# Delta-rule attention in a decoder layer: products of two stacked heads on 64 rows, state and update in one product

**Trace summary.** One profiled execution on the slowest core, in us unless ns is written; L12 is line 12 of the kernel. 1 busy time (PEld: TensorE's weight loads), 2 busy tenths in 40 slices (PEclk: granted clock), 3 DMA queues, 4 the chain that ended last, 5 costly groups with the idle time before them and its releaser, 6 DMA issues.

```text
span 150.4 us, 4611 instructions; the slowest of 8 cores (144.4 to 150.4 us)
## 1 busy us (share of the span) xinstructions
PE 112.2 (75%) x2052; PEld 77.6 (52%) x2055; DVE 81.8 (54%) x144; ACT 51.8 (34%) x114; POOL 19.9 (13%) x19
## 2 busy tenths in 40 slices
PE   6567994999970045795455599479999999999970
PEld 2146664744460034584445457346744556878840
DVE  0066035899936999999000059953176287543021
ACT  3010699589166404585021107215004103011300
POOL 0000000000799980000000000000020100000002
PEclk9996899599997555555555555955999999999998
DMA  3999980003858920000000058999200000000001
GB/s 61 232 270 309 323 326 28 7 13 16 125 73 278 276 79 4 4 4 4 4 4 4 0 166 222 272 219 352 90 0 0 0 0 0 4 2 0 0 0 35
DMA packets 8654, 14.32 MB, mean 95 GB/s; under 512 B 641, under 2 KB 6331, under 8 KB 8507
## 3 DMA queue, kind: packets, MB, share of 16 engines
q1 hardware_dynamic: 8203, 13.66, 32.8%
q10 hardware_dynamic: 432, 0.38, 1.2%
HBM read 13.87 MB, written 0.16 MB: 93 GB/s over the span
## 4 chain that ended last, share of the span: by engine, by line
PE 53%; issue 20%; DVE 15%; DMA 7%; ACT 1%; POOL 1%; SPq 1%; POOLq 0%; DVEq 0%
PE bank L608 17%; PE bank L591 9%; PE bank L791 7%; PE bank L601 7%; DMA qvb<-in_qvb 7%; PE bank L623 3%; PE bank L769 3%; DVE two L1117 3%; DVE two L1110 1%; PE bank L639 1%; PE bank L780 1%; DVE tt L1111 1%; PE bank L733 1%; PE bank L725 1%; DVE bc_b L1251 1%
## 5 line engine op out<-in xcount | busy, mean ns | idle before, releaser
L601 PE MATMUL bank<-zeros 128*128 128x512 bf16 x112 | 28.2, 404 | 4.3 <-issue 3.1
L1078 DVE TENSOR_TENSOR_SCAN hst_all<-decay,hst_all 128x1024 f32<-128x1024 f32 x8 | 22.3, 2806 | 1.8 <-ACT decay L880 1.5
L608 PE MATMUL bank<-vkp,tiles 32*32 32x32 f32 (+1 forms) x768 | 13.2, 215 | 13.0 <-issue 12.0
L601 PEld LDWEIGHTS bank<-zeros 128*128 128x128 bf16 x115 | 11.6, 103 | 18.1 <-issue 5.8
L608 PEld LDWEIGHTS bank<-vkp,tiles 32*32 32x32 f32 x768 | 11.9, 138 | 14.2 <-issue 12.5
L880 ACT ACTIVATE decay<-delta,neg_a 128x255 f32<-128x255 f32 x32 | 13.5, 495 | 13.4 <-DVE hst_all L1078 12.0
L591 PE MATMUL bank<-hst_all,const 128*128 128x256 f32 x32 | 14.7, 622 | 0.0
L453 DVE TENSOR_TENSOR hst_all<-du,bc_b 128x1024 f32<-128x1024 f32 x4 | 4.9, 1216 | 16.6 <-PE bank L591 16.6
L523 POOL TENSOR_SCALAR ln_r<-ln_mv 128x1 f32<-128x1 f32 (+1 forms) x3 | 0.7, 222 | 89.3 <-DVEq L1041 89.3
L769 PE MATMUL bank<-w,x3T 128*128 128x352 f32 x36 | 11.8, 464 | 0.0
L453 POOL TENSOR_TENSOR hst_all<-du,bc_b 128x1024 f32<-128x1024 f32 x4 | 11.7, 2953 | 0.1
(11 more groups left out here) (138 smaller groups left out, 143.3 us busy)
## 6 DMA issues: line engine op xcount, KB each, us to landing
w<-in_w SPq DMA_DIRECT2D x3, 1056.0 KB, 16.1
bc_b<-scr_x SPq DMA_DIRECT2D x4, 512.0 KB, 11.7
w<-in_w SPq DMA_DIRECT2D x1, 1664.0 KB, 16.8
b<-in_b SPq DMA_DIRECT2D x1, 1584.0 KB, 9.5
w<-in_w SPq DMA_DIRECT2D x1, 1536.0 KB, 20.2
bc_c<-scr_x SPq DMA_DIRECT2D x4, 256.0 KB, 12.4
qvb<-in_qvb SPq DMA_DIRECT2D x1, 768.0 KB, 10.4
late<-in_late SPq DMA_DIRECT2D x1, 528.0 KB, 10.7
```

The costliest lines, as they stand in the source:

```text
L601: pe.matmul(bank[IDLE_BANK][:, 0:IDLE_N], zeros[:, 0:P], zeros[:, :], start=True, stop=True)
L608: mm = pe.matmul(o[r, at], w.rearrange("p g n -> p (g n)"), moving[r], start=start, stop=stop, skip_group_check=True)
L1078: dve.tensor_tensor_scan(h, flat(decay[i % 2][:, :, :, :]), h, 0.0, ALU.mult, ALU.add).then_inc(s_scan, 1)
```

**Starting point.**

- median of 3 runs: 151.71 us (150.63 to 152.32)
- profiled execution: 152.16 us
- its span on the slowest core: 150.4 us (cores 144.4 to 150.4)
- TensorE busy, weight loads busy: 112.2 us (75%), 77.6 us (52%)
- VectorE, ScalarE, GpSimd busy: 81.8, 51.8, 19.9 us
- chain of waits: TensorE, issue, VectorE, DMA: 53%, 20%, 15%, 7% of the span
- largest line of the chain: L608, the small products: 17%

**Computes.**

```python
def step(S, inp):                                  # over 256 times, per head
    qt, kt, vt, bt = inp
    v_pred = einsum('bhk,bhkv->bhv', kt, S)
    delta = (vt - v_pred) * bt[..., None]
    S = S + kt[..., None] * delta[:, :, None, :]
    return S, einsum('bhk,bhkv->bhv', qt, S)
...
q, k = l2n(q), l2n(k);  q = q * dh ** (-0.5)
o = delta_rule(q, k, silu(x @ Wv), sigmoid(x @ Wb))
o = o * rsqrt(mean(o * o, axis=-1) + EPS) * o_norm_weight
x = layernorm(x + o @ Wo)
x = layernorm(x + ssm(ctx, z=x));  x = layernorm(x + moe(x))
```

**Change tried.** Two heads' keys and times are stacked: stationary tiles of 64 rows hold, for two heads, 32 rows of state (I - G for the next state, the corrected Q for the output) beside 32 rows of time (K for the state, P for the output), and the moving operand holds the state above U in the same way. So one product of 64 rows gives a chunk's next state, and one its output; H and the base are no longer made by themselves. The identity and Q are put into the bank of GQ by one product of 128x128 on 256 columns for every four chunks, and the products of G and of the corrected Q accumulate on them. ScalarE makes the time rows of the tiles ("times", four wide copies), VectorE adds the state rows ("top", four operations for every four chunks in place of three for every eight), and the work goes in quarters of four chunks. The sum of squares of O is a reduction on VectorE rather than a product; the output is normalised and multiplied by Wo in two halves of 128 rows. Products write to the neighbouring block of 32 rows (`t ^ swap`). The number of small products goes from 864 (P, UW, GQ and base 128 each, H 120, S 112, O 120) to 632 (P, UW, GQ and O 128 each, S 120), as the code has them.

```diff
-FILL = {("k", 0): 9, ("P0", 0): 8, ("dt", 0): 8, ("UW0", 0): 38, ("ms", 0): 2, ("wo", 0): 9, ("yT", 0): 26, ("x3T", 0): 12, ("score", 0): 3}
-PARTS = 4
+FILL = {("k", 0): 9, ("P0", 0): 8, ("dt", 0): 8, ("UW0", 0): 38, ("wo1", 0): 9, ("yT", 0): 26, ("x3T", 0): 12, ("score", 0): 3}
...
+    times = op("act", "times", 0, 4.2, [a])
+    wos = op("act", "wos", 0, .7, [times])
     tile_t = op("act", "tile_t", 0, 1.3, [s])
-    uw, w_, u_, gq, h_ = [], [], [], [], []
-    def parts(name, count, us, after, takes, ins):
-        key = op("pe", name, 0, us, after, takes=takes, ins=ins)
-        for i in range(1, count):
-            key = op("pe", name, i, us, [key], ins=ins)
-        return key
-    for c in range(2):
-        uw.append(parts(f"UW{c}", PARTS, .48, [tile_t, a, vt, *uw], [f"UW{c}"], 32))
-    for c in range(2):
-        w_.append(op("dve", f"UW{c}", 0, .7, [uw[c], *w_]))
-        u_.append(op("act", f"UW{c}", 0, .4, [w_[c], *u_], frees=[f"UW{c}"]))
-        p = parts(f"GQ{c}", PARTS, .48, [w_[c], *gq], [f"GQ{c}"], 32)
-        gq.append(op("dve", f"GQ{c}", 0, 1.3, [p], frees=[f"GQ{c}"]))
-        h_.append(parts(f"H{c}", PARTS, .48, [u_[c], *h_], [f"H{c}"], 32))
-    tile_u = op("act", "tile_u", 0, 1.3, [u_[1]])
-    s = op("act", "H0", 0, .2, [h_[0]])
-    tile_s, base, o = [], [], []
-    for c in range(1, NREC + 1):
-        p = op("pe", f"S{c}", 0, .35, [s, gq[c // CH], h_[c // CH]], ins=16)
-        s = op("act", f"S{c}", 0, .2, [p], frees=[f"H{c // CH}"] * (c in (CH - 1, NREC)))
-        if c in (CH - 1, NREC):
-            tile_s.append(op("act", f"tile_s{c // CH}", 0, .85, [s, h_[c // CH]]))
-    for c in range(4):
-        base.append(parts(f"base{c}", PARTS // 2, .48, [tile_u, *base], ["O"] * (c == 0), 32))
-    for c in range(2):
-        o.append(parts(f"O{c}", PARTS, .48, [base[3], tile_s[c], gq[1], *o], [], 32))
-    o = op("act", "O1", 0, 1.1, [o[1]], frees=["O"])
-    ms = op("pe", "ms", 0, 1.0, [o], takes=["ms"])
-    ms = op("act", "ms", 0, 2.6, [ms], frees=["ms"])
-    on = op("dve", "on", 0, .8, [ms])
-    wo = op("pe", "wo", 0, 1.8, [on], takes=["wo"], ins=8)
-    ln = op("dve", "ln", 0, 1.9, [wo], frees=["wo"])
-    ln = op("pool", "ln", 0, .6, [ln])
+    uw, tw, gq, top, copy, step, out = [], [], [], [], [], [], []
+    for q in range(NQ):
+        uw.append(op("pe", f"UW{q}", 0, 1.1, [tile_t, a, vt, *uw[-1:]], takes=[f"R{q}"], ins=66))
+        tw.append(op("dve", f"UW{q}", 0, .42, [uw[q], *tw[-1:]]))
+        gq.append(op("pe", f"GQ{q}", 0, 1.7, [tw[q], *gq[-1:]], takes=[f"GQ{q}"], ins=64))
+        top.append(op("dve", f"top{q}", 0, 1.65, [gq[q], *top[-1:]], frees=[f"GQ{q}"]))
+    for c in range(NC):
+        q = c // CQ
+        copy.append(op("act", f"mv{c}", 0, .22, [tw[q], times, *step[-1:], *copy[-1:]], frees=[f"R{q}"] * (c % CQ == CQ - 1)))
+        if c < NC - 1:
+            step.append(op("pe", f"S{c}", 0, .35, [copy[c], top[q], tw[(c + 1) // CQ]], ins=16))
+    done = []
+    for q in range(NQ):
+        for part in range(2):
+            out.append(op("pe", f"O{q}", part, .55, [copy[CQ * q + 2 * part + 1], top[q], *out[-1:]], takes=[f"O{q // 2}"] * (q % 2 == 0 and part == 0), ins=32))
+        if q % 2:
+            j = q // 2
+            a = op("act", f"osq{j}", 0, .45, [out[-1]])
+            a = op("dve", f"osum{j}", 0, .4, [a])
+            a = op("act", f"ors{j}", 0, .5, [a])
+            d = op("dve", f"on{j}", 0, .9, [a], frees=[f"O{j}"])
+            p = op("pe", f"wo{j}", 0, .9, [d, wos], takes=[f"wo{j}"], ins=8)
+            done.append(op("dve", f"ln{j}", 0, .9, [p, *done[-1:]], frees=[f"wo{j}"]))
+            if j:
+                tables = op("act", "silu", 0, 1.3, [a])
...
-            def products(o, at, k, half, c, moving, start, stop):
+            def products(o, at, stationary, moving, swap, start=True):
                 for t in range(NT):
-                    r = slice(TP * t, TP * t + TP)
-                    w = hcg[r, half, c, :, :] if k == TILE_K else tiles[k][r, c // CH, half, c % CH, :, :]
-                    mm = pe.matmul(o[r, at], w.rearrange("p g n -> p (g n)"), moving[r], start=start, stop=stop, skip_group_check=True)
+                    r, to = slice(TP * t, TP * t + TP), TP * (t ^ swap)
+                    mm = pe.matmul(o[to:to + TP, at], stationary[r].rearrange("p g n -> p (g n)"), moving[r],
+                                   start=start, stop=True, skip_group_check=True)
+                return mm
+            def stacked(out_at, kind, c):
+                for half in range(2):
+                    for odd in range(2):
+                        for two_ in range(2):
+                            r = slice(2 * TP * two_, 2 * TP * two_ + 2 * TP)
+                            to = TP * (2 * two_ + (odd ^ 1 if kind == 0 else odd))
+                            mm = pe.matmul(out_at(half, odd, slice(to, to + TP)),
+                                           steps[r, odd, place(half, c), kind, :, :].rearrange("p g n -> p (g n)"),
+                                           mv[r, 2 * half + odd, c, :], start=True, stop=True, skip_group_check=True)
...
+                    q = int(name[2])
+                    pe.wait_ge(s_kc, NQ)
+                    o = fill(f"R{q}")
+                    if q == 0:
+                        pe.matmul(o[:, 0:4 * CQ * DH].rearrange("p (s c n) -> p s c n", s=4, c=CQ)[:, :, 0, :], zeros[:, 0:P],
+                                  zeros[:, 0:4 * DH], start=True, stop=True)
+                    blocks = o[:, :].rearrange("p (b n) -> p b n", n=DH)
+                    for half in range(2):
+                        for c in range(CQ):
+                            m = 2 * CQ * q + CQ * half + c
+                            for t in range(NT):
+                                r = slice(TP * t, TP * t + TP)
+                                at, w_at = CQ * (2 * half + t % 2) + c, 4 * CQ + CQ * half + c
+                                mm = pe.matmul(blocks[r, at:w_at + 1:w_at - at, :], tile_t[r, m, :, :].rearrange("p g n -> p (g n)"),
+                                               vkp[r, m, 0:2 * C], start=True, stop=True, skip_group_check=True)
+                    filled(f"R{q}", mm)
...
+                    pe.wait_ge(s_tile_w, q + 1)
+                    eq = ekq[:, 2 * CQ * q:2 * CQ * q + 2 * CQ, :].rearrange("p m (k n) -> p m k n", k=3)[:, :, 0:3:2, :]
+                    pe.matmul(o[:, 0:4 * CQ * C].rearrange("p (m k n) -> p m k n", k=2, n=C), ident, eq, start=True, stop=True)
+                    for j in range(2 * CQ):
+                        m = 2 * CQ * q + j
+                        mm = products(o, slice(2 * C * j, 2 * C * j + 2 * C), tile_w[:, m, :, :], vkp[:, m, C:W3], 1, False)
...
+                    stacked(lambda half, odd, r: nxt[r, 2 * half + odd, (c + 1) % CQ, :], 0, c).then_inc(s_rec, 1)
...
-                        mm = products(o, slice(at, at + C), TILE_KT, half, c, hcn(k_uv[:, :])[:, half, c, :],
-                                      half == 0 and c % CH == 0, False)
...
-                        products(o, slice(at, at + C), TILE_U, half, c, vkp[:, half, c, 2 * C:W3], half == 0 and c == 0, False)
...
+                    for c in range(CQ * q + 2 * part, CQ * q + 2 * part + 2):
+                        mm = stacked(lambda half, odd, r: o[r, half, c % CH, :], 1, c)
...
+                if name == "times":
+                    act.wait_ge(s_kc, NQ)
+                    for odd in range(2):
+                        for g in range(HT):
+                            act.activation(steps[:, odd, :, :, g, :], vkp[:, :, C:W3].rearrange("p m (k n) -> p m k n", k=2), ACT.Copy,
+                                           scale=time_mask[:, HT * odd + g:HT * odd + g + 1]).then_inc(s_times, 1)
+                if name == "wos":
+                    act.wait_ge(s_late, 16)
+                    act.activation(wo, wo, ACT.Copy, scale=onorm[:, 0:1]).then_inc(s_wos, 1)
...
+                if name[:2] == "mv":
+                    c = int(name[2:])
+                    key = f"R{c // CQ}"
+                    o = take(key)[:, 0:4 * CQ * DH].rearrange("p (s c n) -> p s c n", s=4, c=CQ)[:, :, c % CQ, :]
+                    act.wait_ge(s_tile_w, c // CQ + 1)
+                    if c:
+                        act.wait_ge(s_rec, c)
+                    act.activation(mv[:, :, c, :], o, ACT.Copy).then_inc(s_mv, 1)
...
+                if name[:3] == "top":
+                    q = int(name[3])
+                    o = take(f"GQ{q}")[:, 0:4 * CQ * C].rearrange("p (m k n) -> p m k n", k=2, n=C)
+                    if q == 0:
+                        dve.wait_ge(s_times, 2 * HT)
+                    for odd in range(2):
+                        for g in range(HT):
+                            to = steps[:, odd, 2 * CQ * q:2 * CQ * q + 2 * CQ, :, g, :]
+                            note(dve.scalar_tensor_tensor(out=to, in0=o, scalar=state_mask[:, HT * odd + g:HT * odd + g + 1],
```

(183 more changed lines are left out.)

140 lines of the change are left out of this document (52 added, 88 removed).

**Effect.** Change in run time: -6.4%.

| | before | changed |
|---|---|---|
| median of 4 runs, same chip | 152.01 us (150.63 to 153.97) | 141.94 us (141.84 to 142.60) |
| span of the profiled execution, slowest core | 150.4 us | 139.5 us |
| TensorE busy | 112.2 us | 109.0 us |
| VectorE busy | 81.8 us | 84.0 us |
| ScalarE busy | 51.8 us | 50.5 us |

The ratio of the times is 0.9363 (95% interval 0.9278 to 0.9448): 10 us faster. TensorE is busy for almost as long as before, so the gain isn't to be seen in its busy time.

What follows compares the result with a forecast made beforehand. The prediction took TensorE between the solve and the output of attention to be bound by arrival of instructions. Its sum was 151.7 - 14.8 (fewer records) + 2 (VectorE) - 2 (split normalisation and Wo), about 137 us, range 130 to 145 us.

Steps and rivals of the forecast that it cites:

- the likeliest case: Whole kernel: 137 us instead of 151.7 us, faster by over 1% with chance 0.94.
- The mechanism: Between solve and output of attention, TensorE is bound by arrival of its instructions, not arithmetic: 32 ns a record.
- fewer instructions for TensorE: Solve to output of attention: 464 fewer records at 32 ns save 14.8 us; O ends near 80 instead of 95.6 us.
- VectorE's idle time: VectorE idled 16.6 us for TensorE's sum of states; shorter attention code should bring those sums forward.
- The four wide products: In attention, products placing the identity and Q: few records added, mostly falling into TensorE's pauses.
- VectorE's added work: About 5 us more on VectorE's nearly full line (finer "top" operations, sums of squares, two transposes); some 2 us lost.
- the split normalisation: With split Wo and one product for the sum of squares less, returns about 2 us.
- (end): Everything after the transposes of the gated output, 35.7 us, was to stay.
- The way to the other side: State chain: 15 steps alternating with ScalarE's decays at 2.3 us, S lasting 35 us: 154 us; slower by over 1%: 0.03.

**Why the prediction was right, and where its sum was off.**

The forecast was 137 us with 130 to 145 us as its range, faster with a chance of 0.94. The kernel took 141.94 us against 152.01 us, 4.9 us more than the likeliest case. The mechanism held; two terms were missing from the sum, and two others were mis-sized.

**The main cause: fewer instructions for TensorE.** The forecast said that between the solve and the output of attention TensorE waits for its instructions, and that 464 fewer records (1472 before, 1008 after) are worth 32 ns each, 14.8 us. From the first product behind the solve to the last of the output the trace has 52.5 us before and 38.0 us after, in the median of the eight cores: 14.5 us. In that stretch TensorE stood in issue, waiting for nothing that the profile shows, for 19.9 us before and 5.1 us after, in the median: 14.8 us less, as much as the stretch itself gained. With 464 records of idle 32x32 products put back into the changed kernel, which nobody waits for, that stretch took 49.7 us, 11.7 us more, and the kernel 155.11 us, where the kernel before took 153.22 us on the same chip: its gain was gone. About the same amount of TensorE's time (6.4 us against some 7 us) put back as 16 wide products cost only 3.4 us of the stretch (4.1 to 4.2 us on the two cores whose granted clock stayed near 0.6; in the median they raised it from 0.57 to 0.69), and the kernel took 145.92 us. So it is the number of instructions that was paid for, and only in part the time of the products. The instruction queue shows it directly: 16 packets in all, 0.26 MB, before; 12 packets, 0.20 MB, after; 16 again with the records put back. And the pauses end with these packets. In the kernel before, all 64 pauses of more than 1 us in issue in that stretch, over the eight cores, end 1.2 to 1.6 us after such a packet has landed, and the packets between 50 and 84 us start 3.8 us apart in the median, about the 4.05 us that the forecast gave a block of records.

That 14.8 us came so near to 14.5 us is in part luck: put back, a record cost 25 ns, not 32 ns. No run says where the 2.8 us between 11.7 and 14.5 us come from.

The Trainium skill, in Advanced Engine Details and Errata, section ISA Cache, says that the instruction cache has lines of 16 KB with 256 instructions each. The trace agrees: 0.26 MB in 16 packets is 16 KB a packet, and the blocks between two pauses are some 127 product records with as many weight loads, about 254 instructions. The 464 records removed and their weight loads are 928 instructions, 3.6 such blocks, and four packets are gone.

**VectorE's idle time was a symptom.** The forecast expected the 16.6 us in which VectorE stood for a sum to be won back by sums that come forward, but behind the shorter attention. That order of cause and effect held: with the sums placed early in the kernel before, and all its products kept, VectorE finished the SSM at 89.3 us, then stood 16.6 us for the output of attention instead, and the kernel took 152.75 us against 153.22 us. Behind the shorter attention VectorE's line now holds the gated output: between the last product of the output and the gated output it is busy for 11.41 of 14.04 us on the slowest core (before: 9.35 of 17.97 us), and TensorE waits 2.79 us there for VectorE's states before the last sums.

**The four wide products cost nothing.** The forecast put them mostly into the pauses. Without them the stretch took 38.3 us against 38.0 us, and the kernel 142.90 us, while TensorE stood in issue for 9.3 us and not 5.1 us: the pauses grew by what the products had filled.

**The stretch behind attention, mis-sized.** The forecast took off 2 us for VectorE's added work (about 5 us; the code's durations add up to 6.0 us) and gave 2 us back for the split normalisation. From the last product of the output to the gated SSM output the trace has 16.6 us before and 14.8 us after: 1.8 us less, not zero. Neither term was measured alone, and the split normalisation need not be the cause: with only the sums of states put earlier in the kernel before, the same stretch took 14.4 us. VectorE's busy time rose by 2.2 us, from 81.8 to 84.0 us.

**What the sum left out: idle products that no longer fit.** The sum has no term for a wait between the gated output and its transposes. Before, 26 idle products ended 0.6 us behind the gated output; now the gated output is ready 1.6 us after the last sum of states begins, not 5.3 us, and the transposes wait 4.3 us for the same 26. With 6 idle products the wait was 0.2 us, the mean granted clock between 101 and 136 us was 0.95 to 1.00 on the eight cores (0.96 to 1.00 with 26, between 103 and 138 us), and the kernel took 139.84 us. The term is the 3.7 us by which the wait grew.

**What the sum left out: a later solve.** The sum has no term ahead of the solve. In the new order the projection of v stands ahead of the last quarter of P (keys against keys and queries) on TensorE, and the solve, which needs all of P, begins at 28.4 us, not 26.4 us. That is 2.0 us in this execution; in the four later kernels with v in the same place it began at 29.6 to 30.1 us. Putting v behind P (with the 6 idle products) brought the solve to 26.1 us, but the kernel still took 139.21 us, since ScalarE, which takes v ahead of the SSM's inputs, then came later to these, and the first scan waited 4.0 us for its inputs, not 1.2 us. So the loss isn't won back by this order alone; whether another order of ScalarE would do it was not tried.

Together: -14.5 (attention) - 1.8 (behind it) + 2.0 (solve) + 3.7 (idle products) + 0.3 (end) = -10.3 us; the spans' medians differ by 148.1 - 138.0 = 10.1 us.

**The way to the other side** was that the chain of 15 states, with ScalarE's decays in between, would take 2.3 us a step. In the trace it runs from 55.1 to about 82.4 us, 1.8 us a step. It is what TensorE waits for late in the stretch (pauses of 0.4 to 1.3 us for ScalarE's copies on the slowest core), but it stayed short enough.

**What to carry to other kernels.**

Where a stream of small products shows even blocks of records with pauses in issue between them, count instructions, not flops: stack operands so that one product does the work of two. A few wide products can lie in the pauses: four cost nothing here, though 16 idle ones cost 3.4 us. When a stage gets shorter, look again at every fixed filler behind it, since idle products that were sized for the old wait become a wait themselves. And idle time of an engine names the wait that it met first, not the cause: move that wait alone in the old kernel before you count its length as a gain.

**What the runs showed of the hardware.**

A granted clock of half speed did not need an idle TensorE. The changed kernel by windows (window; length, busy us and count of PE, PEld, DVE, ACT, POOL; granted clock; DMA share, GB/s):

```profile
37.00:41.00 4.00, 2.23 (x11) 0.79 (x9) 3.90 (x5) 2.59 (x4) 1.73 (x2) 1.00 0.36 74
41.00:45.00 4.00, 1.46 (x94) 1.40 (x98) 1.80 (x4) 1.47 (x3) 3.77 (x4) 0.70 1.02 268
...
65.00:69.00 4.00, 3.54 (x126) 3.10 (x125) 3.68 (x5) 0.72 (x4) 0.00 (x0) 0.50 0.02 4
...
81.00:85.00 4.00, 3.84 (x57) 2.40 (x57) 3.35 (x4) 0.61 (x2) 0.00 (x0) 0.68 0.95 181
85.00:89.00 4.00, 2.18 (x10) 1.11 (x9) 3.82 (x7) 1.81 (x3) 0.00 (x0) 1.00 0.93 222
```

It fell from full speed (2.4 GHz) to half (1.2 GHz) at 42.6 us, while TensorE stood idle for 4.31 us ahead of the first products behind the solve. It was at half between 65 and 69 us although records of TensorE cover 3.54 us of those 4 us. It was at full speed again from 83.6 us, a microsecond before the wide idle products that begin at 84.6 us; TensorE had been running the 128x128 products of the sums and of Wo for most of the time since 78.3 us. So the clock of a stretch has to be read from its own column and not from the busy share.

The other surprise is how little wide products cost between the solve and the output of attention: 4.9 us of TensorE's time, taken out, moved that stretch by 0.3 us (38.0 to 38.3), which is less than its cores differ by (37.4 to 40.6 us).
